# Block 1's order sums stored straight into SBUF instead of through DRAM

**Profiler page.** How to read it: one execution, slowest core, us unless ns; L and a number is a source line. 1 busy time by engine, 2 the same in 40 slices (tenths; PEclk the granted TensorE clock), 3 DMA queues, 4 the chain that set the end, 5 groups by cost and what they waited for, 6 DMA issues and landing times.

```text
span 580.6 us, 12484 instructions; the slowest of 8 cores (569.8 to 580.6 us)
## 1 busy us (share of the span) xinstructions
PE 470.2 (81%) x4788; PEld 355.7 (61%) x4788; DVE 334.6 (58%) x847; ACT 295.4 (51%) x821; POOL 232.8 (40%) x310
## 2 busy tenths in 40 slices
PE   0446565564169698999898999999999999999996
PEld 0334344443158586987577976688776777566662
DVE  0523632125165625475477988898836677478674
ACT  1034444234136533466456775376745666556673
POOL 2122441224120342005553077752255565366664
PEclk9999955556589989999899999999999999999999
DMA  8999999998599989878620002100000000100100
GB/s 249 321 319 319 330 337 327 330 332 286 154 321 305 344 287 321 293 233 310 232 78 1 2 19 73 38 1 1 2 2 1 36 2 1 38 2 0 38 2 37
DMA packets 23547, 91.78 MB, mean 158 GB/s; under 512 B 3840, under 2 KB 10368, under 8 KB 15168
## 3 DMA queue, kind: packets, MB, share of 16 engines
q1 hardware_dynamic: 16432, 74.73, 38.7%
q0 software_dynamic: 4240, 13.90, 7.4%
q10 hardware_dynamic: 2816, 2.36, 1.5%
HBM read 86.78 MB, written 4.19 MB: 157 GB/s over the span
## 4 chain that ended last, share of the span: by engine, by line
PE 51%; DMA 23%; DVE 11%; ACT 5%; issue 5%; POOL 4%; SPq 1%; ACTq 0%; DVEq 0%; POOLq 0%
DMA table<-in_table 20%; PE bank L526 11%; PE bank L720 10%; PE bank L234 9%; PE bank L734 6%; PE bank L627 2%; DMA z_tok<-z 2%; DVE ch_k L1144 2%; PE bank L549 2%; DVE acc_u L1240 1%; PE bank L559 1%; PE bank L672 1%; POOL acc_u L1338 1%; PE bank L660 1%; DVE ch_v L1144 1%
## 5 line engine op out<-in xcount | busy, mean ns | idle before, releaser
L234 PE MATMUL bank<-table,x_scaled 128*32 128x128 f32 x2048 | 96.8, 347 | 60.5 <-DMA table<-in_table 38.3
L234 PEld LDWEIGHTS bank<-table,x_scaled 128*32 128x32 f32 x2048 | 74.5, 138 | 77.0 <-issue 75.6
L1349 POOL DMA_DIRECT2D w_raw<-in_w_all x49 | 27.4, 560 | 153.0 <-DVE w_below L1027 101.0
L1338 POOL TENSOR_TENSOR acc_g<-acc_g 128x256 f32<-128x256 f32 x44 | 37.2, 845 | 62.8 <-DVE acc_g L1240 62.5
L720 PE MATMUL bank<-yt_hi,w_ternary 128*128 128x256 f16 x264 | 59.6, 273 | 0.9 <-DVE ch_v L1144 0.8
L720 PE MATMUL bank<-yt_lo,w_ternary 128*128 128x256 f16 x264 | 59.6, 272 | 0.0
L242 ACT ACTIVATE z_stage<-bank 128x512 f32<-128x512 f32 x32 | 19.1, 596 | 76.4 <-PE bank L234 76.4
L1240 DVE SCALAR_TENSOR_TENSOR acc_g<-bank,w_scale,acc_g 128x256 f32<-128x256 f32 x88 | 38.4, 478 | 32.1 <-ACT acc_g L943 32.1
L526 PE MATMUL bank<-xt_hi,wa_hi 128*128 128x256 f16 x192 | 52.4, 273 | 0.0
L526 PE MATMUL bank<-xt_hi,wa_lo 128*128 128x256 f16 x192 | 52.3, 273 | 0.0
L526 PE MATMUL bank<-xt_lo,wa_hi 128*128 128x256 f16 x192 | 52.3, 273 | 0.0
(11 more groups left out here) (210 smaller groups left out, 1157.1 us busy)
## 6 DMA issues: line engine op xcount, KB each, us to landing
table<-in_table SPq DMA_DIRECT2D x64, 1024.0 KB, 9.5
w_raw<-in_w_all POOLq DMA_DIRECT2D x53, 256.0 KB, 7.7
x_in<-in_x SPq DMA_DIRECT2D x1, 2056.0 KB, 12.4
out<-h SPq DMA_DIRECT2D x8, 256.0 KB, 2.1
z<-z_stage SPq DMA_DIRECT2D x112, 16.0 KB
z_tok<-z ACTq DMA_DIRECT2D x6, 256.0 KB, 3.8
dft_sb<-in_dft SPq DMA_DIRECT2D x1, 512.0 KB, 20.7
w_tok<-z ACTq DMA_DIRECT2D x2, 256.0 KB, 9.5
```

The costliest lines, as they stand in the source:

```text
L234: mm = self.nc.tensor.matmul(out, flat[:, j, m * R:m * R + GROUP], table[:, i, j, :], start=(j == 0 and m > 0), stop=(j == J - 1), tile_po ...
L1338: nc.gpsimd.tensor_tensor(first, first, second, ALU.add).then_inc(sems[f"{kind}_sum"], 1)
L1349: pool.dma_start(raw_of(kind, i), w_all[A_PIECES + i if kind == "m" else i]).then_inc(raw_loaded[n % RAW_RING], 16)
```

**Timings so far.**

| what | value |
|---|---|
| median of 3 runs | 579.82 us (579.59 to 579.87) |
| the profiled execution, time / span of its slowest core | 582.36 / 580.6 us |
| spans of the 8 cores | 569.8 to 580.6 us |
| TensorE busy | 470.2 us (81% of the span) |
| VectorE, ScalarE, GpSimd busy | 334.6, 295.4, 232.8 us |
| moved by DMA | 91.78 MB, mean 158 GB/s; 3840 packets under 512 B of 23547 |
| chain, largest shares | TensorE 51%, DMA 23% (tables 20%), VectorE 11% |

**Reference program.**

```python
# tokenizer: x is (32, 256, 257, 2), real and imaginary coefficients
coeff = jax.lax.complex(xi[..., 0], xi[..., 1]) * sqrt_eig
x = jnp.einsum('nlm,mlk->nkm', coeff, pct)             # order sums: for each order m, over l
h = jnp.fft.irfft(x, n=512, axis=-1, norm='forward')   # transform over the orders; (32, 256, 512)
# one layer
h = h + gated_delta_net(layernorm(h))   # q, k, v, gate projections, causal conv, recurrence, output
h = h + ffn(layernorm(h))               # ternary weights, 512 -> 1408 -> 512
```

**Modification.** Block 1's staging rows are stored by transfers from SBUF to SBUF, each of 8 rows x 1 KB into one partition of `z_first`, eight per pair of steps, and the transform waits for these stores. Nothing is read back for block 1, and the table queue no longer holds. The staging rows are reordered so that the two sequences of a unit stand together. `z` in DRAM now holds block 2 alone, partition first, with one read of 4 KB runs per unit in place of two reads of 1 KB runs. `z_tok` and `w_tok1` become parts of `z_first`. The scaling of the input into `x_scaled` is issued in twice as many instructions of half the size.

```diff
     def store(self, eng, pair):
         eng.wait_ge(self.copied, pair + 1)
         half, n = divmod(pair, H_PAIRS)
         for g in range(GROUPS):
-            src = self.stage[pair % S_RING][g * GROUP:g * GROUP + R, :].rearrange("r (s k) -> r s k", s=2 * SLOTS)
-            at = (n * GROUPS + g) * 2 * SLOTS
-            dst = self.z[half, at:at + 2 * SLOTS].rearrange("s r k -> r s k")
-            eng.dma_start(dst, src).then_inc(self.stored[pair % S_RING], 16)
+            at = sl(2 * GROUPS * n + 2 * g, 2)
+            rows = self.stage[pair % S_RING][g * GROUP:g * GROUP + R, :].rearrange("r (x k) -> r x k", x=2)
+            if half:
+                eng.dma_start(self.z[at].rearrange("x r k -> r x k"), rows).then_inc(self.stored[pair % S_RING], 16)
+            else:
+                for x in range(2):
+                    eng.dma_start(self.z_first[at.start + x:at.start + x + 1, :], rows[:, x]).then_inc(self.stored[pair % S_RING], 16)
...
-    z = nc.dram_tensor("z", [BLOCKS, ORDERS - 1, R, P], F32, kind="Internal").ap()
+    z = nc.dram_tensor("z", [P, R, 2 * P], F32, kind="Internal").ap()
...
+            z_first = sb("z_first", [P, PAIRS * TT * D])
+            z_tiles = [z_first[:, sl(u * TT * D, TT * D)].rearrange("p (t x) -> p t x", t=TT) for u in range(PAIRS)]
...
         for s in range(L_STEPS):
-            if s == H_STEPS:
-                sp.wait_ge(z_loaded[0], 32)
             lg.load(sp, s)
...
-            pe.wait_ge(z_loaded[pair_of(u)], 32 * (block_of(u) + 1))
+            if block_of(u):
+                pe.wait_ge(z_loaded[pair_of(u)], 16)
+            else:
+                lg.wait_stored(pe, H_PAIRS)
             bank_free(pe, job, u)
+            orders = z_in(u).rearrange("p (c n e k) -> p c n e k", c=2, n=TT, e=2)
             for e in range(2):
-                for c in range(2 * e, 2 * e + 2):
-                    mm = nc.tensor.matmul(bank(job, u)[:, sl(e * T, T)], z_in(u)[:, c, sl(i * P, P)],
-                                          dft_sb[:, c, :], start=(c == 2 * e), stop=(c == 2 * e + 1))
+                for c in range(2):
+                    mm = nc.tensor.matmul(bank(job, u)[:, sl(e * T, T)], orders[:, c, i, e, :],
+                                          dft_sb[:, 2 * e + c, :], start=(c == 0), stop=(c == 1))
...
         def load_z(u):
-            if block_of(u):
-                job_filled(act, "norm", u - 1)
-                legendre_over(act)
-            else:
-                lg.wait_stored(act, H_PAIRS)
-            view = z[block_of(u)].rearrange("(x e) (c n) k -> e x c n k", e=2, c=2)[:, :, :, sl(TT * pair_of(u), TT)]
-            for e in range(2):
-                act.dma_start(z_in(u)[:, 2 * e:2 * e + 2, :], view[e].rearrange("x c n k -> x c (n k)")).then_inc(z_loaded[pair_of(u)], 16)
+            if not block_of(u):
+                return
+            job_filled(act, "norm", u - 1)
+            legendre_over(act)
+            at = sl(pair_of(u) * R // PAIRS, R // PAIRS)
+            act.dma_start(z_in(u), z[:, at, :].rearrange("x r k -> x (r k)")).then_inc(z_loaded[pair_of(u)], 16)
...
-                nc.vector.tensor_tensor(
-                    lg.xs[:, j, lo:hi, :].rearrange("p m (c n) -> p m c n", c=2), xv[:, lo:hi],
-                    eig[:, j, lo:hi].unsqueeze(2).unsqueeze(3).to_broadcast([P, hi - lo, 2, SEQS]),
-                    ALU.mult).then_inc(x_scaled, 1)
+                for u in range(PAIRS):
+                    ins = nc.vector.tensor_tensor(
+                        lg.xs[:, j, lo:hi, sl(4 * u, 4)].rearrange("p m (c n) -> p m c n", c=2), xv[:, lo:hi, :, sl(TT * u, TT)],
+                        eig[:, j, lo:hi].unsqueeze(2).unsqueeze(3).to_broadcast([P, hi - lo, 2, TT]), ALU.mult)
+                ins.then_inc(x_scaled, 1)
```

More of the change, by code:

```diff
@@ L185, with sl @@
            g_sum=FC, u_sum=FC, silu=FC, hid=FC, hid_hi=FC, hid_lo=FC)
+def sl(a, n):
+    return slice(a, a + n)
 class Legendre:
@@ L193, in __init__ @@
         self.source, self.source_last = tables
-        self.z = z
+        self.z, self.z_first = z
         self.xs = sb("x_scaled", [P, J, ORDERS + GROUP // R, R])
@@ L240, in copy @@
         if pair >= S_RING:
-            act.wait_ge(self.stored[pair % S_RING], 16 * GROUPS * (pair // S_RING))
+            self.wait_stored(act, pair, [pair % S_RING])
         self.nc.scalar.activation(self.stage[pair % S_RING][:, :], self.banks[pair % 2][:, :], ACT.Copy).then_inc(self.copied, 1)
@@ L247, in store, with wait_stored @@
         for g in range(GROUPS):
-            src = self.stage[pair % S_RING][g * GROUP:g * GROUP + R, :].rearrange("r (s k) -> r s k", s=2 * SLOTS)
-            at = (n * GROUPS + g) * 2 * SLOTS
-            dst = self.z[half, at:at + 2 * SLOTS].rearrange("s r k -> r s k")
-            eng.dma_start(dst, src).then_inc(self.stored[pair % S_RING], 16)
+            at = sl(2 * GROUPS * n + 2 * g, 2)
[5 more added lines that the diff above has]
+                    eng.dma_start(self.z_first[at.start + x:at.start + x + 1, :], rows[:, x]).then_inc(self.stored[pair % S_RING], 16)
     def copier_stores(self, pair):
         return pair % H_PAIRS >= H_PAIRS - 2
-    def wait_stored(self, eng, pairs):
-        for i in range(S_RING):
-            eng.wait_ge(self.stored[i], 16 * GROUPS * len(range(i, pairs, S_RING)))
+    def wait_stored(self, eng, pairs, places=range(S_RING)):
+        for i in places:
+            of_first, of_all = (len(range(i, n, S_RING)) for n in (min(pairs, H_PAIRS), pairs))
+            eng.wait_ge(self.stored[i], 16 * GROUPS * (2 * of_first + of_all - of_first))
 def build(nc, x, sqrt_eig, table, table_last, w_all, dft, consts, masks, conv, ba, norm, gate, out):
-    z = nc.dram_tensor("z", [BLOCKS, ORDERS - 1, R, P], F32, kind="Internal").ap()
+    z = nc.dram_tensor("z", [P, R, 2 * P], F32, kind="Internal").ap()
     with ExitStack() as ctx:
@@ L283, in build @@
         with ExitStack() as first:
-            lg = Legendre(nc, first, banks, (table, table_last), z, sem)
+            z_first = sb("z_first", [P, PAIRS * TT * D])
+            z_tiles = [z_first[:, sl(u * TT * D, TT * D)].rearrange("p (t x) -> p t x", t=TT) for u in range(PAIRS)]
+            lg = Legendre(nc, first, banks, (table, table_last), (z, z_first), sem)
             with ExitStack() as load:
@@ L291, in build @@
             h_of = {u: sb(f"h{u}", [P, TT, D]) for u in range(2)}
-            w_of = {u: sb(f"w_tok{u}", [P, TT, D]) for u in range(2)}
+            w_of = {0: sb("w_tok0", [P, TT, D]), 1: z_tiles[1]}
             small = lambda n, s, d=F32: sb(n, s, d)
-            t.update(xn=sb("xn", [P, TT, D]), work=sb("work", [P, TT, D]), z_tok=sb("z_tok", [P, TT, D]),
+            t.update(xn=sb("xn", [P, TT, D]), work=sb("work", [P, TT, D]), z_tok=z_tiles[0],
                      gm=sb("gm", [P, 2, TT, P]), pt1=sb("pt1", [P, 4 * P]),
@@ L403, in z_in @@
     def z_in(u):
-        return (w_of[1] if u == 1 else z_tok)[:, :, :].rearrange("p t x -> p (t x)").rearrange("p (c x) -> p c x", c=DC)
+        return (w_of[1] if u == 1 else z_tok)[:, :, :].rearrange("p t x -> p (t x)")
     def yt_of(r):
@@ L435, in level_cols @@
         return ap.rearrange("p t (b e i) -> p e t b i", e=2, i=1 << lv)[:, odd_blocks]
-    sl = lambda a, n: slice(a, a + n)
     def after(eng, step, i, k=None):
@@ L990, in vector_program @@
                     xv = xin[:, j, :, :].rearrange("p n (m c) -> p m c n", c=2)
-                    nc.vector.tensor_tensor(lg.xs_last[:, j, SEQS:R], xv[:, ORDERS - 1, 0, :],
-                                            eig[:, j, ORDERS - 1:ORDERS].to_broadcast([P, SEQS]), ALU.mult)
-                    nc.vector.memset(lg.xs[:, j, 0, SEQS:R], 0.0).then_inc(x_scaled, 1)
+                    imag = lambda b: b.rearrange("p (u c n) -> p c u n", u=PAIRS, c=2)[:, 1]
+                    nc.vector.tensor_tensor(imag(lg.xs_last[:, j, 0:R]), xv[:, ORDERS - 1, 0, :].rearrange("p (u n) -> p u n", u=PAIRS),
+                                            eig[:, j, ORDERS - 1:ORDERS].unsqueeze(2).to_broadcast([P, PAIRS, TT]), ALU.mult)
+                    nc.vector.memset(imag(lg.xs[:, j, 0, :]), 0.0).then_inc(x_scaled, 1)
         def setup(_):
```

**Estimate beforehand.** Transfers were taken to bound the kernel ahead of the first transform, TensorE behind it. From 579.8 us, 5 (earlier transform), 0.8 (less TensorE idling) and 0.5 (block 2's read) came off: 573.5 us, range 569.5 to 578.5 us.

**Effect.** Run time went up by 0.57%.

| what | before | after |
|---|---|---|
| median of 4 runs each | 579.71 us | 582.65 us |
| ratio of after to before | | 1.0057 (1.0034 to 1.0079) |
| profiled execution / its slowest core | 582.36 / 580.6 us | 582.59 / 580.8 us (core 1) |
| first transform starts, median of the 8 cores | 154.9 us | 159.4 us |
| block 2's first transform starts, median of the cores | 294.5 us | 296.7 us |

A correction first: 256 orders at eight to a step make 32 steps to a block, in 16 pairs, and not sixteen steps as the description ahead says.

A forecast was written before the change was run, and what follows sets the result against it.

The forecast's parts named there:

- eight of about 0.32 us instead of four for each pair, so about 1.3 us more behind the last copy: Store issues of block 1's last pair, ahead of the first transform: doubled in number, adding about 1.3 us.
- The landing: Block 1's last store before the first transform: 3.10 us plus an estimated 1 us for sharing DMA engines with tables.
- the 6.75 us read back: Block 1's read from DRAM before the first transform: removed with its issue; net of added costs, transform about 5 us earlier.
- Without the hold the transfers recover 6.2 us, so the tables keep up: Gap at 145 to 158 us: transfers regain 6.2 us of lost traffic, so tables keep up with the earlier TensorE.
- the 0.8 us that were taken off: TensorE's idle time from 158 to 200 us, 7.5 us before: expected to shrink by 0.8 us.
- strongest way to the other side: Gap before the first transform: tables crowd out weight pieces and stores, doubled issues delay tables; 582 us, slower side chance 0.07.
- Most of what happens ahead of the transform lasts: After 158 us TensorE works 34.49 of 42 us, so most of what is won earlier should last.
- Block 2's read in 4 KB runs: Block 2's read, on the chain with 3.79 us: its 4 KB runs were to save 0.5 us.

**Why the prediction was wrong.**

Predicted were 573.5 us (569.5 to 578.5), measured 582.65 us: 1.0057 times the time before, where about 1.1% faster was forecast.

**The main cause: queue time of the issues.** Each of block 1's 128 stores from SBUF to SBUF takes 0.63 us of the queue that issues it, eight per pair of steps, so 5.4 us of each 8 us on the queue that also issues the 1 MB tables. That queue's spare time from 26 to 142 us fell from 66.3 to 19.7 us on core 2, the DMA share between 50 and 125 us from 1.00 to 0.945, and ScalarE's copy of the last pair but one, pair 14, came 4 us later (medians of the cores). Leaving out half of the stores of that queue alone brought 7.6 us back (578.04 against 585.61 us on one chip), though this takes out transfers too. Moving half of them, unchanged, to ScalarE's queue brought 2.6 us back. Cutting the old stores to DRAM in four, with not a byte more, cost 4.2%, and most on the cores where one issue took longest.

**The step that failed first: "eight of about 0.32 us instead of four for each pair, so about 1.3 us more behind the last copy".** The step counted only the last pair, and put the doubled issues of the fourteen pairs on the table queue at nothing. That is what failed: the kernel is bound by transfers there, so a late table request is lost time, and 4 us were lost by the time pair 14 was copied. The size was wrong as well. It was read from a store to DRAM, and the new form measured 0.63 us, so the eight at the last pair take 5.2 us and not 2.6. But by itself that part hardly cost: with the eight issues that ScalarE makes in each of its two pairs halved to four, the last store took 6.3 us to land instead of 3.3, the transform started 0.6 us earlier only, and the kernel took 581.75 us, ratio 1.0052 to the kernel before.

**The landing.** Predicted was 3.10 + 1 = 4.1 us; measured 4.70 us on the slowest core, 3.3 us as the median of the cores. That was near enough. Taking out the 6.75 us read back was right too: between the medians of the last copy and of the transform lay 11.6 us before and 9.2 us after. But the gain was 2.4 us and not 5, and the copy itself came 6.9 us later. Together that is the 4.5 us by which the transform was late. Both have a part that belongs to the missing hold, the wait of the table queue ahead of block 2's first table. With a hold put back into the changed kernel, 7.3 us lay between last copy and transform and not 9.2, and the last copy followed pair 14's by 8.0 us and not 10.4.

**"Without the hold the transfers recover 6.2 us, so the tables keep up."** They did fill the gap (330 GB/s on the slowest core), and the tables did keep up: from its first transform to 200 us TensorE idled 3.4 us where it had idled 7.2 (medians of the cores), more than the 0.8 us that were taken off. From 158 to 200 us the share then fell to 0.73 on the slowest core. The table queue's longest wait for TensorE to free one of the three buffers, between 150 and 200 us, was 20.3 us. But the hold had a use that was not seen: it kept tables out of the way of the last stores and of weight pieces that ScalarE takes in program order. Taking it out of the kernel before alone cost 0.68% (583.51 us, the first transform 5.3 us later). In the changed kernel it made no difference to the time, as its 3.8 us at the transform and the later tables cancel: 582.37 us with it, ratio 1.0050, against 1.0057 without. The prediction's strongest way to the other side had named these parts, crowded weight pieces and stores and tables delayed by the doubled issues, and gave 582 us. Falling on the slower side, with a chance of 0.07, it was taken far too lightly. TensorE's longest wait, 12 us there, was 13.5 us.

**Most of what happens ahead of the transform lasts.** This held for the sign, not in full: 4.5 us lost at the first transform became 2.2 us at block 2's first and 2.9 us in the time. Tables already loaded gave back the difference.

**Block 2's read in 4 KB runs.** It was to save 0.5 us of 3.79 us. After, its landing took 4.1 to 4.6 us on the slowest core, and it stood on that core's chain no longer, since TensorE had other work until 300.75 us. No run isolates what the longer runs are worth.

Two statements of the Trainium skill bear on this. Its page "DMA: Bandwidth & Descriptors", section "Issuing engines are not separate DMA queues", says that starting transfers on several engines saves only the time it takes to initiate them, "which is usually small relative to the DMA itself". Here it was not small: 5.4 us in each 8 us pair, and splitting it over two queues took 2.6 us off. Its page "Perfetto Trace Analysis", section "What "DMA-bound" means", lists the sequencer of the issuing engine, solid with DMA slices, as one of the things that can bound a kernel. The trace agrees in part: on core 2 slices of 5.41 us stand with 1.68 us of table issues between them, yet that queue still had 19.7 us of waits in 116 us. Where the old stores were cut in four, core 3's queue had 4.4 us, and its DMA share between 50 and 125 us was 0.83.

What stays open: half of the stores left out brought 7.6 us, half of them moved 2.6 us. Both gave the table queue its spare time back (60.7 and 54.0 us on core 2), but the DMA share was 1.00 in the one and 0.965 in the other, where TensorE waited 10.0 us longer on core 2 for weights that ScalarE begins. How much of the other 5.0 us is ScalarE's share and how much the transfers' own cost was not separated. That they have a cost of their own is likely: with half of all of block 1's stores left out, the copy of pair 14 came at 132.4 us, earlier than the 135.8 us of the kernel before (in traces of two chips).

**What to carry to other kernels.**

Count a transfer's issue as busy time of the queue that issues it, by the form it will have (target, shape), and add it up over all repetitions, not only the last. On a queue that feeds a transfer-bound stage, its spare time, the waits of that queue for a free buffer, is the budget. Before taking a hold out, look for what it keeps the way free for: an in-order engine behind a late weight piece can cost more than the idle transfers did. And before counting on a shorter step, ask what the next one waits for: fewer issues behind the last copy only gave a longer landing.

**What the runs showed of the hardware.**

- A store of 8 rows of 1 KB from SBUF into a single SBUF partition took 0.63 us of the issuing queue, on SyncE and on ScalarE alike and on every core looked at; a store of 16 KB to DRAM took 0.31 to 0.45 us (medians by core and queue).
- The issue to DRAM depended on the core. Before, ScalarE's took 0.32 us as a median on cores 0, 2, 4 and 6 and 0.45 us on cores 1, 3, 5 and 7; with the stores cut in four the table queue's took 0.295 us on cores 0 and 2 and 0.42 us on cores 1 and 3. The issue into an SBUF partition showed no such difference.
